# A state-space decoder layer: TensorE's order in the pair loop, two runs of twelve projection passes for five shorter ones

### Which function is being tuned?

```python
xBC = causal_depthwise_conv(einsum('bld,od->blo', u, W_in)[..., :CONV_DIM], conv_w, conv_b)   # 4 taps
x, B, C = ...                      # 32 heads; B and C have 64 channels a head, x has 8
a = -softplus(A_log); cum = cumsum(a, within a chunk of 128)
CB = einsum('bcqhn,bckhn->bchqk', C, B)
y_intra = einsum('bchqk,bckhp->bcqhp', CB * exp(cum_q - cum_k, masked), x)
states = einsum('bckhn,bckhp->bchpn', B * exp(cum_end - cum), x)
y_inter = einsum('bcqhn,bchpn->bcqhp', C * exp(cum), state of the chunk before)
out = einsum('bli,oi->blo', (y_intra + y_inter + D * x) * silu(z + z_bias), W_out)
```

### Which lines change?

TensorE's body for pair n now opens with what was left of pair n-1 (`end_pair`: the turned state, `weigh` 2, the first two exponents of n, both halves of `from_state`, `weigh` 3), then `turn_w` and the first half of B·C, then units 0 and 1 of the projection without a break; a second block of other products follows, then units 2 and 3 without a break. ScalarE copies the state of pair n-1 at the start of body n, splits the turned weights before the first taps, and copies the turned B after the first two first taps. VectorE runs its taps and products in a new order, with the rest of the weights near the start of the body. The same products are computed. The last pair opens with `end_pair` too.

```diff
@@ ScalarE, body @@
+                if not first:
+                    copy_state(n - 1)
                 decays(n, 0)
                 decays(n, 1)
                 if not first:
                     evacuate_y(n - 1, k + q - 1, r)
-                copy_b(n)
+                if not last(n, 2):
+                    split_w(n + 2, q)
...
                 beside(n, m, km, r, 0)
                 beside(n, m, km, r, 1)
+                copy_b(n)
                 decays(n, 2)
                 decays(n, 3)
                 copy_state_turned(n)
                 beside(n, m, km, r, 2)
-                copy_state(n)
-                if not last(n, 2):
-                    split_w(n + 2, q)
                 beside(n, m, km, r, 3)
...
             def last_pair(n):
 
+                copy_state(n - 1)
@@ VectorE, body @@
-                    if u % 2 == 0:
-                        if u == 0:
-                            other_taps(n, q, 3)
-                        elif not last(n, 1):
-                            other_taps(n + 1, 1 - q, 1)
+                    if u == 0:
+                        other_taps(n, q, 3)
+                        if not last(n, 2):
+                            rest_w(n + 2, q)
+                    if u == 2 and not last(n, 1):
+                        other_taps(n + 1, 1 - q, 0)
+                        other_taps(n + 1, 1 - q, 1)
...
-                    if u % 2 and not last(n, 1):
-                        other_taps(n + 1, 1 - q, u - 1)
-                    if u == 3 and not last(n, 2):
-                        rest_w(n + 2, q)
+                    if u == 3 and not last(n, 1):
+                        other_taps(n + 1, 1 - q, 2)
@@ TensorE @@
-                pe.wait_ge(wtl_done, min(n + 2, PAIRS + 1) if isinstance(n, int) else n + 2)
+                pe.wait_ge(wtl_done, min(n + 3, PAIRS + 1) if isinstance(n, int) else n + 3)
...
-                exponents(n, k, q, 0)
-                exponents(n, k, q, 1)
+                if isinstance(n, int) and n == 1:
+                    pe.wait_ge(wtl_done, 3)
+                    exponents(n, k, q, 0)
+                    exponents(n, k, q, 1)
+                else:
+                    end_pair(n, k, q)
+                if not last(n, 2):
+                    turn_w(n + 2, k + 1, q, lambda: None)
                 b_dot_c(n, q, 0)
-                if not (isinstance(n, int) and n == 1):
-                    weigh(n - 1, r, 3)
+                passes(m, r, 0, range(6))
+                passes(m, r, 1, range(6))
                 turn_b(n, q)
-                passes(m, r, 0, range(6))
-                passes(m, r, 1, range(4))
-                weigh(n, q, 0)
-                passes(m, r, 1, range(4, 6))
                 exponents(n, k, q, 2)
                 exponents(n, k, q, 3)
                 b_dot_c(n, q, 1)
+                weigh(n, q, 0)
                 weigh(n, q, 1)
                 new_state(n, q)
                 passes(m, r, 2, range(6))
-                turn_state(n)
-                passes(m, r, 3, range(4))
-                weigh(n, q, 2)
-                pe.wait_ge(st_read, 2 * n)
-                if not last(n, 2):
-                    turn_w(n + 2, k + 1, q, lambda: None)
-                from_state(n, 0)
-                from_state(n, 1)
-                passes(m, r, 3, range(4, 6))
+                passes(m, r, 3, range(6))
+
+            def end_pair(n, k, q):
+
+                turn_state(n - 1)
+                weigh(n - 1, 1 - q, 2)
+                exponents(n, k, q, 0)
+                exponents(n, k, q, 1)
+                from_state(n - 1, 0)
+                from_state(n - 1, 1)
+                weigh(n - 1, 1 - q, 3)
```

More of the change, by code:

```diff
@@ L1524, in late_parts @@
                             late_onto_o(p, t)
-                exponents(n, k, q, 0)
-                exponents(n, k, q, 1)
+                end_pair(n, k, q)
                 b_dot_c(n, q, 0)
-                weigh(n - 1, 1 - q, 3)
                 turn_b(n, q)
```

### What did one profiled run look like?

The page is one execution under the profiler, slowest core; times in us unless marked ns, Lnnn a source line. Parts: engine busy times, 40 slices in busy tenths (PEclk is TensorE's granted clock), DMA queues, the critical chain, the costliest instruction groups (busy, mean ns, idle before and its releaser), DMA issues.

```text
span 406.9 us, 8800 instructions
## 1 busy us (share of the span) xinstructions
PE 388.3 (95%) x2975; PEld 285.9 (70%) x2975; DVE 332.7 (82%) x564; ACT 228.1 (56%) x422; POOL 176.5 (43%) x208
## 2 busy tenths in 40 slices
PE   2999999999999999998999999799999999999996
PEld 1777666666666666665656577568888888888886
DVE  5797999999999999898989848738958659696685
ACT  7657455554565555558876641584554545546441
POOL 3897411101111011105536750235586755867561
PEclk9999999999999999999999999999999999999999
DMA  6302221322201221015131150000112020200003
GB/s 199 97 8 52 65 60 25 98 58 62 59 22 47 59 62 59 17 51 138 47 105 43 49 159 10 2 0 2 44 35 77 2 78 5 73 2 0 2 1 105
DMA packets 35932, 21.13 MB, mean 52 GB/s; under 512 B 17048, under 2 KB 33760, under 8 KB 35904
## 3 DMA queue, kind: packets, MB, share of 16 engines
q1 hardware_dynamic: 35904, 20.78, 18.5%
HBM read 18.13 MB, written 1.31 MB: 48 GB/s over the span
## 4 chain that ended last, share of the span: by engine, by line
PE 71%; DVE 16%; ACT 5%; issue 3%; POOL 2%; DMA 1%; DVEq 0%; SPq 0%; ACTq 0%; POOLq 0%
PE bank L1273 21%; PE bank L1249 9%; PE bank L1239 8%; PE bank L1467 8%; PE bank L1242 4%; PE bank L1387 4%; PE bank L1455 4%; DVE conv L1011 4%; PE bank L1475 2%; PE bank L1259 2%; PE bank L1414 2%; DVE conv L1218 2%; POOL el L648 1%; DVE xres L1197 1%; DVE stats L954 1%
## 5 line engine op out<-in xcount | busy, mean ns | idle before, releaser
L1011 DVE SCALAR_TENSOR_TENSOR conv<-bank,taps,conv 128x510 f32<-128x510 f32 (+2 forms) x204 | 150.8, 745 | 20.7 <-ACT conv L687 15.8
L1273 PE MATMUL bank<-uth,parts 128*128 128x512 f32 x272 | 96.6, 411 | 0.3 <-DVE conv L1011 0.2
L687 ACT ACTIVATE conv<-bank,tap_b,taps 128x512 f32<-128x512 f32 x68 | 52.9, 778 | 59.1 <-PE bank L1273 59.1
L561 POOL TENSOR_TENSOR ce<-conv,ecx 128x512 f32<-128x512 f32 x15 | 19.4, 1295 | 122.1 <-DVE conv L1011 121.8
L1273 PEld LDWEIGHTS bank<-uth,parts 128*128 128x128 f32 x272 | 51.1, 188 | 14.4 <-DVE conv L1011 3.4
L643 POOL TENSOR_TENSOR ul<-conv,uh 128x512 fp32r<-128x512 f32 x32 | 42.9, 1359 | 38.7 <-ACT uh L912 25.7
L648 POOL TENSOR_TENSOR el<-conv,parts 128x512 fp32r<-128x512 f32 x30 | 44.3, 1502 | 30.3 <-ACT parts L924 30.3
L1273 PE MATMUL bank<-utl,parts 128*128 128x512 f32 x136 | 56.4, 415 | 0.0
L1206 DVE CAST uh<-conv 128x512 fp32r<-128x512 f32 x28 | 25.9, 966 | 22.5 <-ACT conv L908 22.1
L1094 DVE SCALAR_TENSOR_TENSOR g<-dec,bank 128x512 f32<-128x512 f32 x64 | 40.8, 679 | 0.0
L1467 PEld LDWEIGHTS bank<-conv 64*128 64x128 f32 x512 | 31.1, 187 | 13.2 <-issue 11.8
(11 more groups left out here) (204 smaller groups left out, 725.3 us busy)
## 6 DMA issues: line engine op xcount, KB each, us to landing
w_raw<-in_L_attn_W_in_dram SPq DMA_DIRECT2D x17, 256.0 KB, 3.2
ecx<-ecum_dram SPq DMA_DIRECT2D x32, 128.0 KB, 3.0
ew_raw<-in_L_ffn_Wup_dram SPq DMA_DIRECT2D x7, 256.0 KB, 2.9
ew_raw<-in_L_ffn_Wgate_dram SPq DMA_DIRECT2D x7, 256.0 KB, 3.2
ew_raw<-in_L_ffn_Wdown_dram SPq DMA_DIRECT2D x7, 256.0 KB, 4.2
xres<-in_x_dram SPq DMA_DIRECT2D x2, 512.0 KB, 4.1
out_dram<-xres SPq DMA_DIRECT2D x4, 256.0 KB, 2.3
yi<-yev SPq DMA_DIRECT2D x56, 16.0 KB, 1.8
```

What stands on the lines that cost most here:

```text
L687: act.activation(conv[q][:, j, HALF * h:HALF * (h + 1)], bank[u % 2][:], ACT.Identity, bias=tap_b[q][:, j:j + 1], scale=taps[q][:, j, TAPS ...
L1011: dve.scalar_tensor_tensor(out=dst[:, :, d:SEQ], in0=src[:, :, 0:SEQ - d], scalar=taps[q][:, j, TAPS - 1 - d:TAPS - d], in1=dst[:, :, d:SE ...
L1273: ins = pe.matmul(bank[u % 2][:], w, x_t, start=(i == 0), stop=(i == 3 * KD - 1))
```

### What were the times without the change?

| | |
|---|---|
| time, median of 3 (lowest to highest) | 408.76 us (408.66 to 410.18) |
| the profiled execution: time, span | 408.65 us, 406.9 us |
| TensorE busy in the span | 388.3 us (95%) |
| VectorE busy | 332.7 us (82%) |
| ScalarE busy | 228.1 us (56%) |
| projection passes L1273, 272 + 136 | 96.6 us + 56.4 us, 411 and 415 ns each |
| other taps L1011, 204 | 150.8 us, 745 ns each |
| stretch of 130 to 155 us: TensorE, VectorE, ScalarE busy of 25 us | 25.00, 22.86, 13.88 us; granted clock 1.00 |

### What did the forecast say?

TensorE was taken to bound the 12.84 us pair: about 0.6 us off for three cuts, part returned by waits for state and taps, gave about 12.55; 0.29 times 14 is 4 us, so 405.2 us, between 401.5 and 408.8.

### What happened to the run time?

The kernel now needs 0.7% less time.

The changed kernel takes 406.38 us (median of 4 runs, 406.19 to 407.46) against 408.71 us before (408.51 to 410.18): ratio 0.993, 95% interval 0.991 to 0.996. The ratios in this document are those on record for the fast runs, and need not be the quotients of the medians printed beside them. The profiled execution took 407.46 us with a span of 405.7 us, the slowest of the four and the one with the lowest mean granted clock (0.996; the others 0.998), so its trace shows about 1.1 us more loss than the median run has; before it was 408.65 us with a span of 406.9 us at 1.00.

What follows compares the result with a forecast made beforehand.

Steps and rivals of the forecast that it cites:

- TensorE alone bounds the pair: In the pair loop before the change, TensorE has no idle time and sets the pair of 12.84 us.
- an interruption costs about 0.2 us, three of them 0.6: On TensorE, removing three of five cuts in the projection's runs saves about 0.6 us a pair, to 12.2 us.
- `from_state`, now early, waits 0.3 to 0.4 us for the state: On TensorE after unit 3's last pass, the state copied by ScalarE comes late: 0.3 to 0.4 us of waiting.
- The ring in the new order takes about 12.5 us: Unit 0's end, first tap, VectorE's six taps and unit 3 make a loop of about 12.5 us.
- The way to a slower kernel: Early `from_state` and the taps' loop both wait 0.4 us more: pair 13.0 us, kernel about 411 us; slower by over 0.5%, chance 0.10.
- A pair of 12.55 us, 4 us in all: In the steady loop, pairs take about 12.55 us; 0.29 us times 14 gives 4 us.
- The gates of the z path and the pairwise tanh cost up to 0.5 us: In two pairs where ScalarE also does gates after its first taps, the state comes later, costing up to 0.5 us in all.
- the side that was given the highest chance: For the whole kernel: faster by over 0.5%, chance 0.65.

### Why was the prediction right, and where it was not?

**The main cause of the gain** is that a steady pair takes 12.45 us where it took 12.85: two bounds that stood at the same height both got shorter. One is TensorE's own sum, from which three interruptions of the projection's runs by other products were taken. The other is a ring, from the start of projection unit 3 over the products up to the end of unit 0 of the next pair, its first tap on ScalarE and six taps on VectorE, back to unit 3. Putting one interruption back into the changed kernel made the pair 12.77 us. Taking one out of the kernel before, alone, left it at 12.82; moving the transposes of B out of the ring, alone, made it 12.93; both together made it 12.61. Only this one of the three interruptions was tested by itself.

- *TensorE alone bounds the pair; an interruption costs about 0.2 us, three of them 0.6.* For the three together the size held: a pair of 12.45 us holds 0.2 us of waiting for the state, so TensorE's own sum is about 12.25 (an estimate), 0.6 less than before, where 12.2 was forecast. For the one interruption that was tested it was low: 0.32 us in the new order, 0.33 in the old one once the ring was shorter. The forecast had priced the passes on either side of it (0.19 us in the trace) and counted no saving on the eight interrupting matmuls themselves, which take 0.34 us alone and 0.22 next to eight of their kind. And "alone" was wrong: in the kernel before, one interruption less gave 0.03 us, because TensorE then waited 0.29 us for VectorE's taps. That TensorE showed no idle time and VectorE 0.8 us a pair was read as one bound. The ring was priced for the new order only.
- *`from_state`, now early, waits 0.3 to 0.4 us for the state.* It waits 0.2 (`from_state`, the products with the old state, starts 0.76 us after the exponents, where the next product starts 0.56 after them otherwise). The state was read as ready 1.5 to 1.7 us after the last pass starts; it was ready after 1.48, and the forecast's own 1.3 us of products ahead of it then leave the 0.2.
- *The ring in the new order takes about 12.5 us.* It was read too long. In a pair of 12.45 us the six taps end 0.21 us before unit 3 starts, and where unit 3 did wait for them it started 0.06 after their end, so the ring takes about 12.3 us (an estimate). It isn't the tighter bound, but near it; VectorE's own work is 12.0. The way to a slower kernel, with 0.4 us more of waiting both here and for the state, didn't come about.
- *A pair of 12.55 us, 4 us in all.* The pair was forecast 0.1 us too long, and the eight steady pairs from 3 to 11 gave 3.17 us. Over the 15 steps from pair 1 to pair 16, 0.40 each would be 6 us (an estimate); 2.3 were measured, against 3.5 forecast.
- *The gates of the z path and the pairwise tanh cost up to 0.5 us.* This is the term that was mis-sized most: from pair 11 to pair 13 the changed kernel loses 2.83 us to the one before, where two steady pairs would have gained 0.80, so the term was about 3.6 us. I counted only the state's copy. The copy of the turned B had also gone behind the two first taps, and there the gates of pair 12 stand ahead of it: TensorE waited 1.90 us for it, then 1.32 and 1.01 for states, and its clock fell to the lower level for some 3.4 us. With the gates moved into ScalarE's gaps, pairs 11 to 14 took 38.28 us instead of 43.64, which shows the cause; the kernel still took 406.15 us, because GpSimd, which works on the gates' results, then held TensorE 2.08 us and the clock fell there.
- *The first pair* wasn't in the sum. It ends 1.46 us later, since TensorE waits 1.3 us ahead of the first exponents, where the program makes it wait for VectorE to read the bank that the next weights are turned into. With the exponents and the first B·C products ahead of that wait, it ended 1.36 us earlier; the whole took 406.54 us, so that gain was not kept.

The time, 406.38 us, fell in the range and on the side that was given the highest chance, but in part by luck, by errors that offset each other: a steady pair better than forecast, and the first pair and the pairs with gates worse. How much of the gap between 2.3 and 6 us is waiting and how much is the clock after a wait was not separated by a run of its own; in the trace, 3.50 us of the 5.35 that pairs 11 to 13 take above two steady ones are waits, which leaves about 1.85 for the clock (an estimate).

### What carries over to other kernels?

A fully busy engine is not proof that it is the only bound: follow the ring of buffers through the other engines too, and if both come to the same length, expect one edit alone to give next to nothing (0.03 us a pair, and -0.08 for the other) and both together to give the gain (0.24). When an order is tuned for the steady body of a loop, price the unrolled iterations that carry extra work by the same order: each copy that now stands behind that work is a new wait, and here two pairs lost 2.8 us, against the 6 that fifteen at the steady gain would have given. Moving such work aside needs a look at who takes it up next.

### What did the hardware show that was not expected?

TensorE's granted clock fell to the lower level after waits of 2 us and less in an otherwise full loop: 0.50 in the stretch of 188 to 190 us of the changed kernel, after an idle time of 1.90 us, and a mean of 0.74 from 230 to 235 us in the kernel with ScalarE's gates moved aside, around one of 2.08 us. Passes then started 0.43 us apart instead of 0.23. With one interruption taken out of the kernel before, the clock was at 0.50 from 192 to 194 us after waits of only 1.23 and 0.55 us. But the length of a wait alone doesn't decide it: with the first pair's opening reordered, the clock stayed at 1.00 for 6 us after a wait of 1.90 us and fell after the next one, of 1.78; and in the old order with that interruption taken out and the transposes of B moved, it stayed at 1.00 from 180 to 240 us, with a wait of 1.91 us in it. What decides was not found.

The same kernel's time differs from run to run, mostly together with the mean clock. Of the 43 runs of the kernel before that were timed beside the experiments, 23 took 408.47 to 408.85 us at a mean clock of 0.998 to 1.00, and 20 took 410.06 to 410.83: 17 of these at 0.995 to 0.996, but three, 410.44, 410.58 and 410.83 us, at 1.00. The kernel with an interruption put back into the new order took from 410.14 us at 0.998 to 415.27 at 0.991. So a run can differ by about 1.6 us, as much as the effects looked for here, and a fall of the clock is not shown to be the only cause. The period read from the trace told the theories apart where medians did not.
